# Local attention of a four-block network: both key blocks folded into one block of 128 scores per head

## The diff under test

The scores of both key blocks still go to one PSUM bank of 2 x 256 columns, without a mask. VectorE then overwrites the own block's score with the earlier block's wherever the key lies after the query (`copy_predicated`; in the first tile with -1e30), so that maxima, exponentials, scaling, transposes and the copy to SBUF work on 128 columns per head. The transposed block is multiplied with the own block's values; for query tiles 1 to 3 GpSimd multiplies it with a 0/1 table (`wrapped`), and TensorE adds the product of that with the difference of the two blocks' values (`v_step`, once per sequence on GpSimd). The score banks become three for most pairs, one matmul of 512 columns on unrelated weights (two for pairs 6 and 7) is put ahead of each pair's transposes, a pair's values come before the younger pair's transposes in TensorE's program, the transposed blocks have four buffers, and VectorE scales twelve of 32 pairs.

```diff
-MASKED_TWICE = range(14), range(4)
+FILLED = (1,) * 6 + (2,) * 2 + (1,) * 24
-NORMALISED_ON_DVE = (5, 8, 11, 14, 19, 27, 30, 31)
+NORMALISED_ON_DVE = (8, 10, 12, 14, 16, 19, 20, 23, 25, 27, 28, 31)
...
-        prob = sb("prob", [P, 4, 2, KB])
-        pT = sb("pT", [P, 2, 2, 2, P])
+        prob = sb("prob", [P, 4, 2, P])
+        pT = sb("pT", [P, 4, 2, P])
+        pT_wrapped = sb("pT_wrapped", [P, 2, 2, P])
+        v_step = sb("v_step", [P, T - 1, H1, DH1])
...
+        score_banks = s_ps[:, 0], s_ps[:, 1], ab_ps[:, 1].rearrange("p (h k) -> p h k", k=KB)
+
+        def bank_of(it, n):
+
+            rotating = PAIRS1 <= n < (NS if last_step(it) else NS - 6)
+            return (n - PAIRS1) % 3 if rotating else n % 2
+
+        def earlier(it, n):
+
+            return score_banks[bank_of(it, n)][:, :, 0:P]
+
+        def own(it, n):
+
+            return score_banks[bank_of(it, n)][:, :, P:KB]
...
+            def value_steps(it):
+
+                pool.wait_ge(vg_ready, (it + 1) * T)
+                after(pool, pv_done, it * NS)
+                nc.gpsimd.tensor_tensor(v_step[:], v[:, 0:T - 1, :, 0:DH1], v[:, 1:T, :, 0:DH1], ALU.subtract).then_inc(v_step_ready, 1)
+
+            def wrapped(it, n):
+
+                if n < PAIRS1:
+                    return
+                G = it * NS + n
+                pool.wait_ge(pT_ready, G + 1)
+                after(pool, pv_done, G - 1)
+                nc.gpsimd.tensor_tensor(pT_wrapped[:, n % 2], pT[:, n % 4], earlier_query, ALU.mult).then_inc(wrapped_ready, 1)
...
-                for n in range(NS):
-                    normalise(it, n)
+                value_steps(it)
+                for n in range(NS + 2):
+                    if n < NS:
+                        normalise(it, n)
+                    wrapped(it, n - 2)
...
                 for h in range(2):
-                    last = nc.scalar.activation(prob[:, n % 4, h, keys_of(i)], s_ps[:, n % 2, h, keys_of(i)], ACT.Exp, bias=nmax[:, n % 4, h:h + 1],
+                    last = nc.scalar.activation(prob[:, n % 4, h], own(it, n)[:, h], ACT.Exp, bias=nmax[:, n % 4, h:h + 1],
                                                 accum_out=psum[:, n % 4, h:h + 1])
...
-                after(act, pv_done, G - 1)
-                nc.scalar.copy(pT[:, n % 2, :, b[0]:2], t_ps[:, n % 2, :, b[0]:2]).then_inc(pT_ready, 1)
+                after(act, pv_done, G - 3)
+                nc.scalar.copy(pT[:, n % 4], t_ps[:, n % 2, 0]).then_inc(pT_ready, 1)
...
                 dve.wait_ge(s_ready, G + 1)
+                link(nc.vector.copy_predicated(own(it, n), later_key, earlier(it, n) if n >= PAIRS1 else never[:].unsqueeze(1).to_broadcast([P, 2, P])))
 
                 after(dve, exp_ready, G - 3)
-                nc.vector.tensor_reduce(nmax[:, n % 4], s_ps[:, n % 2, :, keys_of(i)], AX.X, ALU.max, negate=True).then_inc(max_ready, 1)
+                nc.vector.tensor_reduce(nmax[:, n % 4], own(it, n), AX.X, ALU.max, negate=True).then_inc(max_ready, 1)
...
-                after(pe, exp_ready, G - 1)
+                used = [m for m in range(n) if bank_of(it, m) == bank_of(it, n)]
+                after(pe, exp_ready, it * NS + (used[-1] + 1 if used else 0))
                 keys_ = slice(max(i - 1, 0) * P, (i + 1) * P)
-                if n in MASKED_TWICE[it]:
-                    nc.tensor.matmul(s_ps[:, n % 2], identb[:], maskb[:], start=True, stop=False, skip_group_check=True)
-                nc.tensor.matmul(s_ps[:, n % 2, :, keys_of(i)], identb[:], maskb[:, :, keys_of(i)], start=True, stop=False, skip_group_check=True)
+                into = slice(0 if i else P, KB)
...
-                    last = nc.tensor.matmul(s_ps[:, n % 2, h, keys_of(i)], q4[r4, slot, i * P:(i + 1) * P], k4[r4, slot, keys_], start=False, stop=(h == 1), skip_group_check=True)
+                    last = nc.tensor.matmul(score_banks[bank_of(it, n)][:, h, into], q4[r4, slot, i * P:(i + 1) * P], k4[r4, slot, keys_], start=True, stop=True)
...
+                for _ in range(FILLED[n]):
+                    nc.tensor.matmul(t_ps[:, n % 2].rearrange("p h b q -> p (h b q)"), wqk[0][:, 0, 0:P], wqk[0][:, 0], start=True, stop=True)
                 for h in range(2):
-                    for b in blocks_of(i):
-                        last = nc.tensor.transpose(t_ps[:, n % 2, h, b], prob[:, n % 4, h, b * P:(b + 1) * P], ident)
+                    last = nc.tensor.transpose(t_ps[:, n % 2, 0, h], prob[:, n % 4, h], ident)
...
+                if i:
+                    pe.wait_ge(wrapped_ready, it * (NS - PAIRS1) + n - PAIRS1 + 1)
+                if n == PAIRS1:
+                    pe.wait_ge(v_step_ready, it + 1)
                 for h in range(2):
                     g, quarter = divmod(head_of(j, h), P // ROWS)
-                    for b in blocks_of(i):
-                        last = nc.tensor.matmul(oT[i][quarter * ROWS:(quarter + 1) * ROWS, g], v[:, i - 1 + b, head_of(j, h)], pT[:, n % 2, h, b], start=(b == blocks_of(i)[0]), stop=(b == 1))
+                    last = nc.tensor.matmul(oT[i][quarter * ROWS:(quarter + 1) * ROWS, g], v[:, i, head_of(j, h)], pT[:, n % 4, h], start=True, stop=(i == 0))
+                    if i:
+                        last = nc.tensor.matmul(oT[i][quarter * ROWS:quarter * ROWS + DH1, g], v_step[:, i - 1, head_of(j, h)], pT_wrapped[:, n % 2, h], start=False, stop=True)
...
+                    if n >= LAG_P:
+                        values(it, n - LAG_P)
                     if LAG_T <= n < NS + LAG_T:
                         transposes(it, n - LAG_T)
-                    if n >= LAG_P:
-                        values(it, n - LAG_P)
...
-    window = np.concatenate([np.where(k > q, 0, -1e30), np.where(k <= q, 0, -1e30)], 1).astype(f32)
+    window = np.concatenate([k > q, q > k], 1).astype(f32)
```

More of the change, by code:

```diff
@@ L1577, in attn1_phase @@
         cols, b1, a, half, ident, window = (consts[:, lo:hi] for lo, hi in zip(ends, ends[1:]))
+        later_key = window[:, 0:P].bitcast(mybir.dt.int32).unsqueeze(1).to_broadcast([P, 2, P])
+        earlier_query = window[:, P:KB].unsqueeze(1).to_broadcast([P, 2, P])
+        eps = sb("eps", [P, T])
         head_consts, head_consts_landed, head_score = head
@@ L1581, in attn1_phase @@
         head_gate = moe_consts(head_consts, NE, False)[0].rearrange("p (c e) -> p c e", c=DC)
-        eps = sb("eps", [P, T])
         head_rates = sb("head_rates", [P, 2, T])
-        identb = sb("identb", [P, P], BF16)
-        maskb = sb("maskb", [P, 2, KB], BF16)
+        never = sb("never", [P, 1])
         carrier = sb("carrier", [P, 1])
@@ L1635, in attn1_phase @@
         head_logits = o_ps[:, 0:T * NE].rearrange("p (t e) -> p t e", e=NE)
-        const_ready = sem("const_ready")
         v_cleared = sem("v_cleared")
+        v_step_ready = sem("v_step_ready")
+        wrapped_ready = sem("wrapped_ready")
         var_ready = sem("var_ready")
@@ L1706, in bodies @@
                 body(it)
-        def keys_of(i):
-            return slice(0 if i else P, KB)
+        score_banks = s_ps[:, 0], s_ps[:, 1], ab_ps[:, 1].rearrange("p (h k) -> p h k", k=KB)
[6 more added lines that the diff above has]
+            return score_banks[bank_of(it, n)][:, :, P:KB]
         def head_of(j, h):
             return 4 * (j // 2) + 2 * h + j % 2
-        def blocks_of(i):
-            return range(0 if i else 1, 2)
         def hT_bank(it, c):
@@ L1724, in scale_by_inverse @@
         def scale_by_inverse(eng, n):
-            keys_ = keys_of(n // PAIRS1)
-            p = prob[:, n % 4, :, keys_]
-            return eng.tensor_tensor(p, p, inv[:, n % 4].unsqueeze(2).to_broadcast([P, 2, KB])[:, :, keys_], ALU.mult)
+            p = prob[:, n % 4]
+            return eng.tensor_tensor(p, p, inv[:, n % 4].unsqueeze(2).to_broadcast([P, 2, P]), ALU.mult)
         def normalised_before(it, n):
@@ L1874, in exp @@
             def exp(it, n):
-                i = n // PAIRS1
                 G = it * NS + n
@@ L1886, in pT_copy @@
             def pT_copy(it, n):
-                i = n // PAIRS1
-                b = blocks_of(i)
                 G = it * NS + n
                 act.wait_ge(t_ready, G + 1)
-                after(act, pv_done, G - 1)
-                nc.scalar.copy(pT[:, n % 2, :, b[0]:2], t_ps[:, n % 2, :, b[0]:2]).then_inc(pT_ready, 1)
+                after(act, pv_done, G - 3)
+                nc.scalar.copy(pT[:, n % 4], t_ps[:, n % 2, 0]).then_inc(pT_ready, 1)
             def mix_copy(it, t):
@@ L2081, in maxima @@
             def maxima(it, n):
-                i = n // (H1 // 2)
                 G = it * NS + n
                 dve.wait_ge(s_ready, G + 1)
+                link(nc.vector.copy_predicated(own(it, n), later_key, earlier(it, n) if n >= PAIRS1 else never[:].unsqueeze(1).to_broadcast([P, 2, P])))
                 after(dve, exp_ready, G - 3)
-                nc.vector.tensor_reduce(nmax[:, n % 4], s_ps[:, n % 2, :, keys_of(i)], AX.X, ALU.max, negate=True).then_inc(max_ready, 1)
```

(17 more changed lines are left out.)

## The program it belongs to

```python
BSZ, T, D, H, WIN, N = (2, 512, 256, 16, 128, 64)   # DH = D // H = 16
h = _layernorm(x, ln1_g, ln1_b)
q = heads(h @ WQ + bQ)
k = heads(h @ WK + bK)
v = heads(h @ WV + bV)
scores = jnp.einsum('bhqd,bhkd->bhqk', q, k) / jnp.sqrt(jnp.float32(DH))
i = jnp.arange(Tlen)
diff = i[:, None] - i[None, :]
allowed = (diff >= 0) & (diff < WIN)
scores = jnp.where(allowed, scores, -jnp.inf)
attn = jax.nn.softmax(scores, axis=-1)
ao = jnp.einsum('bhqk,bhkd->bhqd', attn, v)
```

## Baseline

| what | value |
|---|---|
| time, median of 3 runs | 750.78 us |
| the profiled execution's own time | 756.17 us |
| its span on the slowest core | 754.2 us |
| PE busy | 646.2 us (86%) |
| PEld busy | 519.2 us (69%) |
| DVE busy | 487.2 us (65%) |
| ACT busy | 354.4 us (47%) |
| POOL busy | 256.2 us (34%) |
| first and last score matmul of the block | 426.0 and 605.6 us |

### One profiled run, no edit

One profiled execution on the slowest core, in us unless ns is written; L12 is line 12 of the kernel. 1 busy time (PEld: TensorE's weight loads), 2 busy tenths in 40 slices (PEclk: granted clock), 3 DMA queues, 4 the chain that ended last, 5 costly groups with the idle time before them and its releaser, 6 DMA issues. The chain is left out here.

```text
span 754.2 us, 19816 instructions; the slowest of 8 cores (741.9 to 754.2 us)
## 1 busy us (share of the span) xinstructions
PE 646.2 (86%) x8323; PEld 519.2 (69%) x8323; DVE 487.2 (65%) x1066; ACT 354.4 (47%) x763; POOL 256.2 (34%) x275
## 2 busy tenths in 40 slices
PE   3568789979987877988967899998899989699997
PEld 2557678768876766867755556676756667588886
DVE  3667776866776746798785665565376563474854
ACT  3555544644542314533422477743487744535221
POOL 2456434233231003332346166614055630233000
PEclk9868789999999987999999999999999999887888
DMA  8433211321220007600000000000000050000000
GB/s 195 109 87 74 57 44 46 75 71 46 63 55 3 18 1 200 237 2 0 1 1 0 1 2 1 1 1 1 0 1 2 2 173 1 1 1 1 29 0 29
DMA packets 12440, 30.79 MB, mean 41 GB/s; under 512 B 1984, under 2 KB 6848, under 8 KB 11584
## 3 DMA queue, kind: packets, MB, share of 16 engines
q1 hardware_dynamic: 12352, 29.53, 14.6%
HBM read 19.03 MB, written 2.10 MB: 28 GB/s over the span
## 5 line engine op out<-in xcount | busy, mean ns | idle before, releaser
L1728 POOL TENSOR_TENSOR c_prob<-c_prob,c_inv 128x512 f32<-128x512 f32 (+1 forms) x48 | 44.5, 931 | 82.0 <-DVE c_inv L2096 81.8
L1882 ACT ACTIVATE c_prob<-c_s_ps,c_nmax 128x256 f32<-128x256 f32 (+1 forms) x128 | 56.4, 447 | 31.5 <-DVE c_nmax L2088 31.2
L2088 DVE TENSOR_REDUCE c_nmax<-c_s_ps 128x2 f32<-128x512 f32 (+1 forms) x64 | 39.8, 623 | 43.7 <-PE c_s_ps L2356 43.5
L1008 POOL TENSOR_TENSOR a_swap<-a_swap,a_consts 128x512 f32<-128x512 f32 x16 | 25.6, 1598 | 123.2 <-DMA a_swap<-a_raw 123.0
L76 PE MATMUL a_w_ps<-a_xT_hi,a_wqk_hi 128*128 128x256 f32 x128 | 42.6, 333 | 9.6 <-ACT a_raw L1062 6.3
L1465 PE MATMUL a_w_ps<-a_v,a_pT 32*32 32x64 f32 x1024 | 21.3, 241 | 22.0 <-ACT a_v L1039 19.4
L77 PE MATMUL a_w_ps<-a_xT_hi,a_wqk_lo 128*128 128x256 f32 x128 | 39.3, 307 | 0.0
L78 PE MATMUL a_w_ps<-a_xT_lo,a_wqk_hi 128*128 128x256 f32 x128 | 39.2, 306 | 0.0
L2373 PE MATMUL c_t_ps<-c_consts,c_prob 128*128 128x128 f32 x224 | 38.4, 287 | 0.0
L76 PEld LDWEIGHTS a_w_ps<-a_xT_hi,a_wqk_hi 128*128 128x128 f32 x128 | 28.2, 220 | 12.2 <-issue 7.5
L1894 ACT COPY c_pT<-c_t_ps 128x512 f32<-128x512 f32 (+1 forms) x64 | 34.2, 534 | 4.8 <-PE c_ab_ps L2392 4.8
(11 more groups left out here) (393 smaller groups left out, 2174.9 us busy)
## 6 DMA issues: line engine op xcount, KB each, us to landing
a_swap<-a_raw SPq DMA_DIRECT2D x64, 128.0 KB, 2.4
b_wgu_raw<-ffn_wgu_d SPq DMA_DIRECT2D x9, 256.0 KB, 2.9
a_wqk_raw<-attn_wqk_d SPq DMA_DIRECT2D x4, 512.0 KB, 7.5
c_w_raw<-attn_w SPq DMA_DIRECT2D x2, 1024.0 KB, 16.6
d_wgu_raw<-ffn_wgu_d SPq DMA_DIRECT2D x1, 2048.0 KB, 10.5
b_wd_raw<-ffn_wd_d SPq DMA_DIRECT2D x1, 1152.0 KB, 7.7
a_wv_raw<-attn_wv_d SPq DMA_DIRECT2D x2, 512.0 KB, 13.7
a_wo_raw<-attn_wo_d SPq DMA_DIRECT2D x2, 512.0 KB, 4.9
```

What stands on the lines that cost most here:

```text
L1008: nc.gpsimd.tensor_tensor(q_sw, q_sw, table(sin), ALU.mult)
L1728: return eng.tensor_tensor(p, p, inv[:, n % 4].unsqueeze(2).to_broadcast([P, 2, KB])[:, :, keys_], ALU.mult)
L1882: last = nc.scalar.activation(prob[:, n % 4, h, keys_of(i)], s_ps[:, n % 2, h, keys_of(i)], ACT.Exp, bias=nmax[:, n % 4, h:h + 1], accum_o ...
L2088: nc.vector.tensor_reduce(nmax[:, n % 4], s_ps[:, n % 2, :, keys_of(i)], AX.X, ALU.max, negate=True).then_inc(max_ready, 1)
```

## Expected

The prediction took TensorE, busy throughout at full clock, to bound the pair loop: 16 us saved over 48 two-block pairs, 3 us back through POOL, net about 13 us, giving 738 us, 8 times in 10 between 726 and 752.

## Measured

New time over old: 1.013, so slower.

| | before | after |
|---|---|---|
| time, median of 5 runs | 750.26 us | 759.02 us |
| ratio, 95% interval | | 1.013 (1.0105 to 1.0155) |
| the profiled execution's own time | 756.17 us | 762.83 us |
| its span on the slowest core | 754.2 us | 761.0 us |
| PE / DVE / ACT / POOL busy there | 646.2 / 487.2 / 354.4 / 256.2 us | 644.4 / 496.3 / 336.6 / 267.8 us |

A forecast was written before the change was run, and what follows sets the result against it.

The forecast's parts named there:

- a sum of 13 us saved: Whole kernel: net saving of about 13 us, from 16 us less TensorE work and 3 us back for POOL.
- TensorE sets the pace at full clock: Pair loop: TensorE's busy time fills the whole stretch at full clock, 1.91 us a two-block pair; DVE, ACT, POOL have slack.
- A pair falls to about 1.6 us, 0.33 less: TensorE, two-block pair: mask (0.32) and two transposes (0.29) go, filler returns 0.24 to 0.32; 1.91 falls to about 1.6 us.
- the 0.24 to 0.32 forecast: TensorE, each two-block pair: the filler of 512 columns puts 0.24 to 0.32 us back.
- Over the 48 pairs with two blocks that is 16 us: Pair loop: 0.33 us less TensorE time a pair over the 48 two-block pairs saves 16 us.
- POOL needs about 1.75 us a pair and holds the first eight two-block pairs: 3 us back: First eight two-block pairs of each sequence: POOL, with the new product, needs about 1.75 us a pair; 3 us lost.
- In the 16 one-block pairs nothing gained: The 16 one-block pairs: DVE's predicated copy cancels its shorter maxima and nothing else shrinks, so nothing gained.
- DVE's maxima fall from 0.69 to 0.42 and the copy adds 0.42: DVE in the pair loop: maxima fall from 0.69 to 0.42 us, the predicated copy adds about 0.42 us.
- The way in which it was to get slower: POOL's product near 1.0 to 1.5 us, POOL pacing 48 pairs at 2.2 us: about 765 us; slower by over 2%, chance 0.09.

## Looking back

### Why the prediction was wrong

Forecast were 738 us (726 to 752), by a sum of 13 us saved; measured were 759.02, a ratio of 1.013 to the kernel before (750.26).

**The main cause** is a step that the forecast did not have: it read TensorE's clock as given ("busy time fills the whole stretch at full clock") and took time off TensorE's work under it. In the changed kernel TensorE waits up to 1.3 us at a time for GpSimd's new product, and on seven of eight cores its granted clock falls from 2.4 to 1.2 GHz at the end of such a wait or within 2 us of it, for 10 to 14 us at a time. Of two cores with the same 1345 matmuls in the block, the one that kept its clock took 224.2 us, the other, at a mean of 0.94, took 236.9: the clock costs 12.7 us, more than the whole loss of 8.8. With 66 useless matmuls put into TensorE's waits, all eight cores kept the clock, the block took 226.0 us, and the loss was gone (ratio 0.9888, 0.9815 to 0.9961; of that gain only about 1 us, the block's, can be put down to the kernel). At full clock the unfilled kernel would have saved 2.8 us in the block, which gives an estimate of 747 us (750.26 less 2.8), inside the range. So the clock is what put the time outside it and turned the sign; the other errors below cost most of the 13 us.

The Trainium skill bears on this: its page "TensorE: Matmul & The Clock Gate", section "A second HAM failure mode: psum-queue depth-cycling", tells of a kernel in which frequent micro-idles between groups of matmuls make the clock oscillate. This case's trace agrees on seven of eight cores: no wait for the product was longer than 1.3 us, and the clock fell after them.

Point by point:

- "TensorE sets the pace at full clock" held for the kernel before: 1.00 on all cores through both loops.
- "A pair falls to about 1.6 us, 0.33 less" was nearly right: 1.64 us against 1.91, so 0.27 less. TensorE's slot for the filler is 0.34 us, a little over the 0.24 to 0.32 forecast.
- "Over the 48 pairs with two blocks that is 16 us" was too much. At 0.27 us a pair it is 13.0, and TensorE's busy time in the block fell by 13.5 us on the core that kept its clock. With the product left out the block took 216.0 us at full clock, 11.0 less than before.
- "POOL needs about 1.75 us a pair and holds the first eight two-block pairs: 3 us back" was the wrong kind of cost and too small. GpSimd (POOL) did not pace these pairs: they took 1.8 us each at full clock, with GpSimd busy for 1.3 of it. (From the forecast's own rows about 1.6 comes out, not 1.75: 1.36, less five scalings of 1.04 and plus four of 0.61 over eight pairs, plus the product's 0.61.) The product took 0.64 us, near the forecast. What cost was its place: it stands in GpSimd's program behind blocks of 1.5 us (bias) and 2.6 us (mixing), and TensorE stood waiting for it at seven or eight of the 48 pairs. With the product left out, its value product fed with the unmasked block, the block was 8.2 us shorter at full clock (216.0 against 224.2): 2.3 of it in those first pairs, about as forecast, and 5.9 later, where the forecast had put nothing.
- "In the 16 one-block pairs nothing gained" was right as a number: from the first score to the ninth pair's, at full clock, the first sequence won 0.3 us (14.2 to 13.9) and the second lost 0.4 (13.1 to 13.5). The reason given, VectorE's added copy, was not tested; TensorE's longest wait there was 0.9 us for GpSimd's scaling.
- "DVE's maxima fall from 0.69 to 0.42 and the copy adds 0.42" was right: the maxima of 256 columns took 0.424 us, the copy 0.429.
- The way in which it was to get slower, the product at 1.0 to 1.5 us and POOL at 2.2 us a pair, did not happen: at most 0.70. The sign was lost to the clock, for which the forecast had no term.

The account at the block, on profiles of one execution each: 227.0 us before; 11.0 won by less work where the product is free (216.0); 8.2 given back by the product's waits (224.2); 12.7 more by the clock (236.9). At full clock the changed kernel is where the old one stands when just the second mask matmul of its 18 pairs that have one is left out (224.0 us).

What is not settled: why one core of eight kept its clock with the same waits, and why six cores fall early in the second sequence once the product's waits are filled, at a wait (0.87 us for GpSimd's scaling) that cost no core its clock in the changed kernel. It is not the longest single wait that decides: the kernel before waited 1.3 us for the copies of the queries at the start of each loop and kept its clock, and with GpSimd's mixing and bias steps spread over the pairs the waits for the product reached 2.9 us, 11.4 in all, at a mean clock of 0.96. In the block TensorE was idle for 11.9 us before, for 22.6 in the changed kernel on the core that kept its clock, and for 10.3 with the waits filled. The 66 matmuls are work as well as filling: the runs show that filling TensorE's idle time keeps the clock, and leave open which property of that idle time loses it.

### What to carry to other kernels

When a change takes work off TensorE, ask where TensorE will then wait, and count the clock with the work: waits of up to 1.3 us cost 12.7 us in two sequences, because on most cores 10 us and more ran at half clock after them. Filler belongs ahead of a wait, where it takes idle time, not behind it, where it takes working time: without the 68 matmuls behind the waits five of eight cores were 4 us faster in the block; with 66 more, put ahead of the waits, all eight took about 226.0 us, where most had taken 236.9. An operation that joins a busy engine's program costs by what stands in front of it there, not by its share of that engine's time; and with eight cores a fall on one of them is the time of all: with the product left out seven cores took 216 us for the block, one 229, and the kernel gained nothing.

### What the runs showed of the hardware

- A fall of the clock did not need a long stop: it came after waits of at most 1.3 us, in one case after two of 0.35 us with one of 1.26 us eleven us earlier. The half clock then lasted 10 to 14 us on cores 0 and 3 of the changed kernel, about 30 us on one core of the kernel without the product (0.55 from 545 to 580 us).
- Nor did a wait of that length bring a fall by itself: the kernel before waited 1.3 us for the copies of the queries at the start of each loop and kept 1.00 on all eight cores.
- The same instructions met it differently: in the changed kernel, core 2 had the same waits (8.0 us for the product) and no fall in the loops, while six others fell at the same pair, 41.5 to 41.7 us after their first scores; in the kernel before without its second masks one core of eight fell, for about 34 us of its first sequence (0.50 from 438.5 to 472 us).
- GpSimd's product of 128x256 took 0.64 us at a median and 0.70 at most on core 3, steadier than the scaling beside it (0.61 and 1.06).
